# Causal mask of the row maxima as one bf16 product of 128 columns, and a reordered opening, in a four-layer transformer kernel

## The edit

The mask product now multiplies a bf16 identity with one bf16 mask block of 128 columns and is added to the diagonal block of the scores alone; before, it was an fp32r product of 256 columns. `tri`, `ones` and the raw ternary weights are kept in `gw` and `x3`, which are not yet used then. The five loads that the first products need (identity, `wq`, `wk`, `bq`, `bk`) come first and have a semaphore of their own; the other loads are awaited at places 20 and 22 or later. `q4` and `k4` are cleared on GpSimd. The ternary weights are made on VectorE at places 38 and 42. For the first sequence, chunks 1 and 3 of the split queries and keys use a second buffer (a part of `xhl`), and the first pair is loaded back directly behind the second chunk. `SIDE_AT` is empty, so `bank_of_step` always gives the bank of before.

```diff
-        identr = sb("identr", [P, P], F32R)
-        cmask = sb("cmask", [P, 3 * P], F32R)
+        identb = sb("identb", [P, P], BF16)
+        cmask = sb("cmask", [P, P], BF16)
...
+        FIRST_LOADS = [(ident[:], dram["ident"]), (wq[:], dram["wq"]), (wk[:], dram["wk"]), (bq[:], dram["bq"]), (bk[:], dram["bk"])]
...
+        SIDE_AT = ()
+        CLEAR_AT, SUM_AT, TERN_AT = 20, 38, 42
...
+        def bank_of_step(k):
+            return WVB if k in SIDE_AT else SCB
...
+        def pieces(b, n):
+            return xhl[:, :, 0, :] if b == 0 and n % 2 else raw[:]
+
+        def stored(eng, b, n):
+            if b == 0 and n % 2:
+                eng.wait_ge(first_stored, 16 * (n // 2 + 1))
+            else:
+                eng.wait_ge(split_stored, 16 * (n // 2 + 1) if b == 0 else 16 * (4 * b - 2 + n + 1))
...
         # sync
+            for dst, src in FIRST_LOADS:
+                sp.dma_start(dst, src).then_inc(first_loaded, 16)
...
-                if 0 <= r + 4 < UNITS and (r + 4) % MAXIMA == 0:
-                    pair = (r + 4) // MAXIMA
+                soon = b == 0 and r == CHUNK_AT[1] + 3
+                if soon or 0 <= r + 4 < UNITS and (r + 4) % MAXIMA == 0 and (b or r > 0):
+                    pair = 0 if soon else (r + 4) // MAXIMA
                     g = b * PAIRS + pair
-                    sp.wait_ge(split_stored, 64 * b + (32 if pair < NT else 64))
+                    for n in range(2 if pair < NT else 4):
+                        stored(sp, b, n)
...
-                        sp.wait_ge(const_v, 16)
+                        sp.wait_ge(cleared, 3)
...
         # gpsimd
+            g_.memset(q4[:].bitcast(F32), 0.0).then_inc(cleared, 1)
+            g_.memset(k4[:].bitcast(F32), 0.0).then_inc(cleared, 1)
+            g_.memset(tri, 0.0).then_inc(const_p, 1)
             g_.memset(mhalf[:], -0.5).then_inc(const_p, 1)
             g_.memset(eps[:], LN_EPS).then_inc(const_p, 1)
-            g_.memset(tri, 0.0).then_inc(const_p, 1)
             g_.memset(zero[:], 0.0).then_inc(const_p, 1)
             pool.wait_ge(const_p, 4)
-            g_.affine_select(out=tri[:, P:2 * P], in_=tri[:, P:2 * P], compare_op=ALU.is_ge, fill=MASKED, base=0,
+            g_.affine_select(out=tri, in_=tri, compare_op=ALU.is_ge, fill=MASKED, base=0,
                              pattern=[[-1, P]], channel_multiplier=1).then_inc(const_g, 1)
-            all_loaded(pool)
+            pool.wait_ge(cleared, 2)
             pool.wait_ge(const_g, 1)
+            g_.memset(k4[MROW:MROW + 1].bitcast(F32), 1.0).then_inc(cleared, 1)
+            pool.wait_ge(cleared, 3)
...
         # scalar
-            all_loaded(act)
-            a.activation(identr[:], ident[:], ACT.Copy).then_inc(const_a, 1)
+            act.wait_ge(first_loaded, 16 * len(FIRST_LOADS))
+            a.activation(identb[:], ident[:], ACT.Copy).then_inc(const_a, 1)
             act.wait_ge(const_g, 1)
             a.activation(cmask[:], tri, ACT.Copy).then_inc(const_a, 1)
...
         # vector
-            v.memset(q4[:].bitcast(F32), 0.0).then_inc(const_v, 1)
-            v.memset(k4[:].bitcast(F32), 0.0).then_inc(const_v, 1)
...
-            all_loaded(dve)
+            dve.wait_ge(first_loaded, 16 * len(FIRST_LOADS))
...
+            def ternary(b, r):
+                if b == 0 and r == CLEAR_AT:
+                    all_loaded(dve)
+                if b == 0 and r == SUM_AT:
+                    v.tensor_reduce(out=tsum[:, 0:1], in_=wt, axis=AX.XY, op=ALU.add,
+                                    apply_absolute_value=True).then_inc(tern_ready, 1)
+                if b == 0 and r == TERN_AT:
...
         # tensor
-            all_loaded(pe)
-            pe.wait_ge(const_v, 10)
-            mm(ps[:, 7, 0:1], ones, tsum[:, 0:1], start=True, stop=True).then_inc(absum_ps, 1)
-            pe.wait_ge(const_v, 16)
-            pe.wait_ge(const_a, 2)
-            pe.wait_ge(scaled_w, 2)
+            pe.wait_ge(first_loaded, 16 * len(FIRST_LOADS))
...
-                    mm(bank[:, columns - 2 * P:columns], identr[:], cmask[:, 0:2 * P] if qt else cmask[:, P:3 * P],
-                       start=False, stop=True).then_inc(mx_ps, 1)
+                    mm(bank[:, qt * P:(qt + 1) * P], identb[:], cmask[:], start=False, stop=True).then_inc(mx_ps, 1)
```

More of the change, by code:

```diff
@@ L143, in first_layers @@
         gates_out = sb("gates_out", [P, FH, 2, NT, E])
-        wt = pT[:, 0, 0:DK * D].rearrange("p (k n) -> p k n", k=DK)
-        ones = pT[:, 1, 0:P]
-        tri = pT[:, 2, 0:3 * P]
+        wt = x3[:, 0:DK, :]
+        ones = x3[:, DK, 0:P]
+        tri = gw[:, 0, 0:P]
         ps = ctx.enter_context(nc.psum_tensor("psA", [P, 8, BANK], F32))
         MXB, STB, OTB, MIDB, SCB, WVB = (0, 1), (2, 3), 4, 5, 6, 7
+        first_loaded = sem("first_loaded")
         loaded = sem("loaded")
+        cleared = sem("cleared")
+        tern_ready = sem("tern_ready")
         const_v = sem("const_v")
@@ L164, in first_layers @@
         split_stored = sem("split_stored")
+        first_stored = sem("first_stored")
         heads_loaded = [sem(f"heads_loaded{i}") for i in range(WINDOW)]
@@ L235, in first_layers @@
         block = ctx.enter_context(nc.Block())
-        LOADS = [(wq[:], dram["wq"]), (wk[:], dram["wk"]), (wv[:], dram["wv"]), (wo[:], dram["wo"]),
-                 (bq[:], dram["bq"]), (bk[:], dram["bk"]), (bv[:], dram["bv"].partition_broadcast(P)),
+        FIRST_LOADS = [(ident[:], dram["ident"]), (wq[:], dram["wq"]), (wk[:], dram["wk"]), (bq[:], dram["bq"]), (bk[:], dram["bk"])]
+        LOADS = [(wv[:], dram["wv"]), (bv[:], dram["bv"].partition_broadcast(P)), (wt, dram["wt"]), (wo[:], dram["wo"]),
                  (bo[:], dram["bo"].partition_broadcast(P)), (gamma[:], dram["gamma"].partition_broadcast(P)),
-                 (beta[:], dram["beta"].partition_broadcast(P)), (wt, dram["wt"]), (w1[:], dram["w1"]),
+                 (beta[:], dram["beta"].partition_broadcast(P)), (w1[:], dram["w1"]),
                  (wp[:], dram["wp"]), (wsel[:], dram["wsel"]), (cos[:], dram["cos"]), (sin[:], dram["sin"]),
                  (rank[:], dram["rank"].partition_broadcast(P)),
-                 (rscale[:], dram["route_scale"].partition_broadcast(P)), (ident[:], dram["ident"])]
+                 (rscale[:], dram["route_scale"].partition_broadcast(P))]
         def all_loaded(eng):
@@ L311, in heads_in @@
                         sp.dma_start(dram["qk"][which, :, c * P:(c + 1) * P, :].rearrange("a p t -> p a t"),
-                                     raw[:].bitcast(F32)).then_inc(split_stored, 16)
-                if 0 <= r + 4 < UNITS and (r + 4) % MAXIMA == 0:
-                    pair = (r + 4) // MAXIMA
+                                     pieces(b, n).bitcast(F32)).then_inc(first_stored if b == 0 and n % 2 else split_stored, 16)
+                soon = b == 0 and r == CHUNK_AT[1] + 3
+                if soon or 0 <= r + 4 < UNITS and (r + 4) % MAXIMA == 0 and (b or r > 0):
+                    pair = 0 if soon else (r + 4) // MAXIMA
                     g = b * PAIRS + pair
-                    sp.wait_ge(split_stored, 64 * b + (32 if pair < NT else 64))
+                    for n in range(2 if pair < NT else 4):
+                        stored(sp, b, n)
                     if g >= WINDOW:
@@ L363, in _ @@
                 sp.wait_ge(m_loaded[i], 16 * B * PAIRS // 2)
-            sp.wait_ge(split_stored, 64 * B)
+            sp.wait_ge(split_stored, 64 * B - 32)
+            sp.wait_ge(first_stored, 32)
             sp.wait_ge(gates_stored, 16 * B)
@@ L474, in middle @@
                 if r == OUT_AT[0]:
+                    if b == 0:
+                        all_loaded(pool)
                     pool.wait_ge(res_loaded, 16 * b + 16)
@@ L524, in project @@
                         act.wait_ge(chunk_ps, 4 * b + n + 1)
-                        if 4 * b + n:
-                            act.wait_ge(split_stored, 16 * (4 * b + n))
-                        a.activation(raw[:, 0, :], ps[:, OTB, :], ACT.Identity,
+                        if b == 0 and n >= 2:
+                            stored(act, 0, n - 2)
+                        elif b:
+                            stored(act, *divmod(4 * b + n - 1, 4))
+                            if b == 1 and n == 0:
+                                stored(act, 0, 2)
+                        a.activation(pieces(b, n)[:, 0, :], ps[:, OTB, :], ACT.Identity,
                                      bias=(bk if which else bq)[:, c:c + 1]).then_inc(hi_ready, 1)
@@ L630, in window @@
                             act.wait_ge(av1_ps, (e1 - RING1) // KV + 1)
-                        a.activation(p1T[:, e1 % RING1, :], ps[:, SCB, :], ACT.Exp, scale=ATT_SCALE).then_inc(exp1_ready, 1)
+                        a.activation(p1T[:, e1 % RING1, :], ps[:, bank_of_step(k), :], ACT.Exp, scale=ATT_SCALE).then_inc(exp1_ready, 1)
             def late(b, r):
@@ L663, in _ @@
             v.memset(ones, 1.0).then_inc(const_v, 1)
```

(47 more changed lines are left out.)

## What the kernel has to compute

```python
q = split_heads(x @ Wq + bq); k = split_heads(x @ Wk + bk); v = split_heads(x @ Wv + bv)
att = einsum('bhtd,bhsd->bhts', q, k) / sqrt(16)
att = where(causal, att, -inf)
o = softmax(att) @ v
y = o @ Wo + bo
x = layernorm(x + layernorm(y) * gamma + beta)
scale = maximum(mean(abs(weight)), EPS)
w_ternary = clip(round(weight / scale), -1, 1)
x = layernorm(x + x @ (w_ternary * scale).T)
x = layernorm(x + windowed_attention(x))
x = layernorm(x + expert_attention(x))
```

## Where the time went without the edit

| what | value |
|---|---|
| median time of 3 runs | 3295.21 us (3288.07 to 3296.4) |
| the profiled execution's own time | 3297.91 us |
| its span | 3296.2 us |
| PE busy | 3023.1 us (92%) |
| weight loads (PEld) busy | 2343.6 us (71%) |
| DVE busy | 2473.9 us (75%) |
| ACT busy | 1582.6 us (48%) |
| POOL busy | 1490.5 us (45%) |
| mean granted TensorE clock | 0.958 of full speed |

### Profiler output for the unedited kernel

How to read it: one execution, slowest core, us unless ns; L and a number is a source line. 1 busy time by engine, 2 the same in 40 slices (tenths; PEclk the granted TensorE clock), 3 DMA queues, 4 the chain that set the end, 5 groups by cost and what they waited for, 6 DMA issues and landing times. The chain is left out here.

```text
span 3296.2 us, 58442 instructions
## 1 busy us (share of the span) xinstructions
PE 3023.1 (92%) x15506; PEld 2343.6 (71%) x15506; DVE 2473.9 (75%) x6556; ACT 1582.6 (48%) x3806; POOL 1490.5 (45%) x2128
## 2 busy tenths in 40 slices
PE   5988989988876479999999999999999999999995
PEld 3555665656543268888888888888888888888884
DVE  4565676676553378888888888888888888888886
ACT  1456666667655234444444444444444444444444
POOL 0223343433332235555545545555555555555556
PEclk9999999999977589999999999999999999999998
DMA  3222212212100040111010110111010101011101
GB/s 96 87 70 70 69 54 80 78 54 68 45 23 23 26 174 25 38 55 38 25 67 26 38 56 37 38 54 38 25 63 29 38 25 67 25 38 54 38 36 66
DMA packets 61581, 169.71 MB, mean 51 GB/s; under 512 B 12432, under 2 KB 26128, under 8 KB 50704
## 3 DMA queue, kind: packets, MB, share of 16 engines
q1 hardware_dynamic: 61456, 168.28, 14.5%
HBM read 132.06 MB, written 35.65 MB: 51 GB/s over the span
## 5 line engine op out<-in xcount | busy, mean ns | idle before, releaser
L1553 PE MATMUL psB<-whl,cT 128*128 128x512 f32 x3120 | 777.0, 397 | 7.7 <-DVE vacc L1435 6.5
L1553 PE MATMUL psB<-whl,xhlB 128*128 128x512 f32 x3072 | 745.8, 392 | 0.3
L1553 PEld LDWEIGHTS psB<-whl,cT 128*128 128x128 f32 x3120 | 579.5, 188 | 146.2 <-DVE vacc L1435 10.3
L1553 PEld LDWEIGHTS psB<-whl,xhlB 128*128 128x128 f32 x3072 | 577.8, 188 | 128.4 <-DVE part L1431 1.7
L1363 ACT ACTIVATE weighted<-psB,go 128x256 f32<-128x256 f32 x1040 | 431.0, 470 | 384.7 <-PE psB L1553 379.4
L1317 POOL TENSOR_TENSOR total<-weighted 128x256 f32<-128x256 f32 x260 | 191.6, 737 | 854.5 <-ACT weighted L1363 820.4
L1435 DVE SCALAR_TENSOR_TENSOR vacc<-psB,gs,vacc 128x128 f32<-128x128 f32 x1536 | 435.5, 343 | 41.4 <-PE psB L1553 40.9
L723 DVE TENSOR_REDUCE nmx<-psA 128x1 f32<-128x128 f32 (+3 forms) x512 | 246.3, 485 | 286.7 <-PE psA L960 283.0
L1317 POOL TENSOR_TENSOR total<-total,weighted 128x256 f32<-128x256 f32 x520 | 400.8, 771 | 76.3 <-ACT weighted L1363 45.1
L1373 ACT ACTIVATE vhl<-vsum 128x128 fp32r<-128x128 f32 x256 | 79.6, 311 | 464.0 <-DVE vsum L1470 464.0
L548 ACT ACTIVATE pT<-psA 128x384 f32<-128x384 f32 (+1 forms) x384 | 199.7, 522 | 165.0 <-PE psA L983 135.0
(11 more groups left out here) (188 smaller groups left out, 5052.6 us busy)
## 6 DMA issues: line engine op xcount, KB each, us to landing
xhlB<-routed_input SPq DMA_DIRECT2D x65, 1024.0 KB, 4.8
stage<-in_wf SPq DMA_DIRECT2D x8, 2304.0 KB, 9.2
split_heads<-raw SPq DMA_DIRECT2D x32, 512.0 KB, 2.8
q<-split_heads SPq DMA_DIRECT2D x192, 64.0 KB, 2.2
k<-split_heads SPq DMA_DIRECT2D x192, 64.0 KB, 2.3
routed_input<-xhl SPq DMA_DIRECT2D x8, 1024.0 KB, 3.9
x_in<-in_x SPq DMA_DIRECT2D x8, 512.0 KB, 4.0
x<-in_x SPq DMA_DIRECT2D x8, 512.0 KB, 4.6
```

The costliest lines, as they stand in the source:

```text
L1553: last = mm(out, stationary(s), moving(m), start=(k == 0), stop=(k == n - 1))
```

## Timing with the edit

New time over old: 0.9964, so close to no change.

The changed kernel took 3283.74 us (median of 10 runs, 3277.63 to 3287.47) against 3294.72 us for the kernel before, measured beside it. The ratio is 0.9964, with a 95% interval of 0.9955 to 0.9973: 11 us or 0.36% less, outside the predicted range of 3242 to 3281 us.

The account below looks back on a forecast made before the run. TensorE was taken to set the first stage's pace, busy 178 of 200 us, with the second stage unchanged. 3295 less 13 us (opening) and 20 us (mask) gave 3262 us, range 3242 to 3281 us.

Parts of the forecast that it names:

- the opening: Start of the first stage: projections start about 10 us earlier, the first pair some 3 us earlier still; 13 us counted.
- the second term: Mask product in TensorE's queue: half the columns free 27 us over 512 products, of which 20 us counted after waits.
- GpSimd's clearing of two tiles: Opening, ahead of the mask copy on ScalarE: should last no longer than to 10 us, but could eat 3 us.
- unit price: Mask product: 256-column products start about 0.12 us apart in an unbroken row, so half the columns free about 0.05 us each.
- The share that passes through: Mask saving in the first stage: 20 of 27 us counted, the rest falling into waits such as ScalarE's exponential.
- The feared way to the other side: First stage: granted clock falls from 0.98 to 0.86, busy PE takes 70 us more, 3330 us; slower had chance 0.03.

## Review

### Why the prediction was wrong

I had forecast 3262 us, from 13 us for the opening (five loads first, ternary weights later, first pair loaded sooner) and 20 us for the shorter mask. The kernel became faster, as forecast, but by 11 us, a third of the sum. The step that failed is the second term, the mask.

**The main cause: the gain is the opening's, and the shorter mask freed almost no time in TensorE's queue.** With the new opening and the mask of before the kernel took 3278.1 us against 3296.4 (ratio 0.9947, 18.3 us less). With the new mask and the opening of before it took 3305.3 us (ratio 1.0023, 8.9 us more). Both together gave 0.9964, 11.0 us less, close to the sum of the two.

**The opening was sized too low: 13 us forecast, 18.3 us measured alone.** I had said that the first transpose would start about 10 us earlier, and the first pair 3 us earlier still. The first transpose moved from 19.1 to 7.1 us and the first score product from 45.1 to 29.2 us, 16 us. GpSimd's clearing of two tiles, which I feared would hold up the mask copy until 10 us, was done at 6.1 us. The mechanism was right: loads that are not needed yet, and VectorE's ternary weights, stood on the path, and both left it at no visible cost: in the trace of the changed kernel no engine's wait after 12 us ends with a constant load or with the ternary weights.

**The mask term was wrong in its unit price.** I had reasoned that products of 256 columns start about 0.12 us apart in an unbroken row, so 128 columns should take half of that. The traces show otherwise. Most mask products are followed by another product with a stationary tile of 128 fp32r columns, the transposed scores above all (320 of 464 in the changed kernel's trace between 80 and 900 us). What counts there is the time from the mask's start to the start of the product after the transposed scores. Where those scores stream 256 columns, it is 119 + 119 = 238 ns with a mask of 256 columns of fp32r, 39 + 202 = 241 ns with 256 columns of bf16, and 39 + 202 = 241 ns with 128 columns of bf16 (medians of the distances between starts). Half the columns, the same sum. Between the two bf16 masks every place can be compared with itself: of the 317 with transposed scores behind the mask and the full clock granted in both traces, 284 have the same sum within 10 ns. Where the product behind the mask has a narrow stationary tile, the saving is there: with the 8 columns of the transposed maxima behind it (51 of the 464) the two distances sum to 149 ns with 256 bf16 columns and 97 ns with 128, and with the 32 columns of the value tile (21 of the 464) to 219 and 166 ns. There is one exception: in front of the next score product of 384 columns, whose stationary tile has 128 columns, seven of ten places were some 50 ns shorter as well. That the number format is not the cause is shown by the bf16 mask of 256 columns, which took 3276.8 us, no more than the fp32r one. What would explain the common case is the weight load of the product behind: if its 128 columns take as long as 256 columns of stream, then behind a mask of 128 columns the rest of the load stands open. This reading fits both widths and both kinds of followers, but not the ten places; no run changed the weight load alone, so it is argued and not shown.

The Trainium skill, page "TensorE: Matmul & The Clock Gate", section "LDWEIGHTS (loading the stationary operand)", gives the time of a weight load as the stationary tile's columns divided by 1.2, in nanoseconds; for 128 columns that is an estimate of 107 ns, the time of 256 streamed columns at full clock. By that rule a mask of 128 columns can't hide the load behind it, and the equal sums of 241 ns agree. The traces record the load of a tile of 128 fp32r columns as longer, 193 to 209 ns at the mean of the score products' groups, but products with such tiles start 0.12 us apart all the same, so the recorded length does not decide it.

**A mask that is recorded shorter is not a gap closed.** The mask's own record went from 285 to 236 ns. The record of the product behind it grew (the 512-column transposed scores from 409 to 496 ns). The distance between the starts of two products that both kernels have is the measure.

The Trainium skill, page "Perfetto Trace Analysis", section "Tensor Engine Instruction (MATMUL, LD_WEIGHTS)", says that the end of a TensorE instruction is estimated by the profiler and not observed. The mask's record, 49 ns shorter where the distance over both products stayed, agrees.

**The share that passes through was also set too high.** I had taken 20 of 27 us, three quarters. With the mask product left out altogether, the 351 places between the 160th and the last of the 512 row maxima (the middle stretch) took 22.8 us less, 65 ns each, where about 126 ns had left the queue: a little over half. ScalarE's exponential then held TensorE for 35.7 us instead of 23.4 us between 200 and 850 us. Had the short mask freed 50 ns at each of 512 places, about 13 us would have come through, by this share; that is an estimate.

**Why the short mask costs several microseconds is only half settled.** With the new opening the kernel took 3276.8 us (bf16) and 3278.1 us (fp32r) with a wide mask in all sequences, 3276.1 us with the short one in the first two only, 3281.5 us with it in the other six, and 3283.7 us with it in all. As ratios to the kernel before these are 0.9942, 0.9947, 0.9945, 0.9957 and 0.9964, with intervals of 0.001 to 0.002 to each side; those of the short and the wide mask in all sequences overlap at their ends. In the middle stretch the changed kernel is not slower (637.7 us, against 638.7 and 639.4 us with the wide masks); 54 of its 351 places have a narrow tile behind the mask, which at 53 ns each is an estimate of 2.9 us of TensorE's queue. The loss lies in two other stretches of its trace, and both go with the granted clock. From the 64th to the 160th maximum (about 100 to 230 us in) the changed kernel took 133.8 us at a mean granted clock of 0.90, the one with 256 bf16 columns 125.6 us at 0.96; the stretches of the other kernels with a mask product lie between (127.8 to 131.5 us at 0.93 to 0.90). From the last maximum to the second stage it was 287.3 us at 0.71 against 283.6 us at 0.73. TensorE's clock was at its lower level, 1.2 GHz, for 27.3 against 10.2 us in the first of these stretches, and for 166.0 against 155.6 us in the second.

What stays open is whether the short mask lowers the clock. I had held that it does so in the first 200 us. The kernel with the short mask in the first two sequences only contradicts this: it took 128.2 us in that stretch, at 0.93, like the one with it in the other six. In the end of the stage the three kernels with the new opening and the wide mask in the late sequences took 283.3 to 283.6 us, and the two with the short one there 287.2 and 287.3 us; but the kernel before, with its wide mask, has the long tail too (287.0 us at 0.71). Each of these stretches is known from one execution of each kernel. So the clock explains where the time of these traces went; that the mask's width moved the clock is suggested by the mask alone being slower (1.0023, interval 1.0011 to 1.0034), not shown. Of the 5.6 us by which the trace of that kernel is longer, 2.7 us stand in the second stage, where there is no mask product and the clock was at its lower level no longer than before (45.6 against 46.4 us), so the clock is not the whole of it either.

**The feared way to the other side** was a fall of the clock to 0.86 in the whole stage. It did not come: the middle stretch kept 0.97. But a small piece of it goes with the some 6 us of the opening's 16 that were lost between the 64th and the 160th maximum: the clock was at its lower level there for 27.3 us, against 17.1 us in the kernel before.

### What to carry to other kernels

Before you price a shorter matmul by its columns, look at the product behind it: with the transposed scores and their stationary tile of 128 fp32r columns there, going from 256 to 128 streamed columns gave nothing, and in front of a tile of 8 or 32 columns it gave about 50 ns. Measure it from start to start over both products, not by the duration of one. In an opening, sort the loads by their first use and give the needed ones a semaphore of their own: here five of nineteen loads were enough to start 12 us earlier, and the other loads held nobody up at the places where they are now awaited.

### What the runs showed of the hardware that was not expected

VectorE's scaling of `wq`, 128 x 512 in fp32, took 0.43 us before and 2.85 us after, with the same operands. In the changed kernel it ran beside GpSimd's filling of one row of `k4`, and the two ended within 0.3 us of each other (timeline of the changed kernel):

```profile
6.97 2.65 POOL L474 MEMSET k<- 1x3072 f32 x1
...
7.06 2.85 DVE L704 TENSOR_SCALAR wq<-wq 128x512 f32<-128x512 f32 x1 [1.43 <-DMA bk<-in_bk]
```

It reads as if VectorE had been held until GpSimd was done, and the other kernels bear this out, as the order of the two starts differs among them. Where GpSimd's work started first, the scaling took 2.85 us, 2.88 us (no mask product) and 2.60 us (short mask in the last six sequences), and ended 0.3 us behind it each time. Where the scaling started first, it took 0.43 us (the wide mask in fp32r, the wide mask in bf16, and the short mask in the first two sequences). One of each, first with the short mask in the last six sequences, then with the wide bf16 mask:

```profile
7.18 2.65 POOL L474 MEMSET k<- 1x3072 f32 x1
7.52 2.60 DVE L704 TENSOR_SCALAR wq<-wq 128x512 f32<-128x512 f32 x1 [1.88 <-DMA bk<-in_bk]
...
6.63 0.43 DVE L704 TENSOR_SCALAR wq<-wq 128x512 f32<-128x512 f32 x1 [1.00 <-DMA bk<-in_bk]
7.34 2.65 POOL L474 MEMSET k<- 1x3072 f32 x1
```

The copy of the first transposes came in time all the same, at 10.10 us.

The weight load of the 128 x 128 identity takes half the time in bf16 (groups of weight loads by shape, 100 to 1180 us). Before:

```profile
L960 PEld LDWEIGHTS psA<-cmask,identr 128*128 128x128 f32 x460 | 90.1, 196 | 14.2 <-issue 6.2
```

and after:

```profile
L1000 PEld LDWEIGHTS psA<-cmask,identb 128*128 128x128 bf16 x447 | 44.2, 99 | 68.2 <-issue 47.6
```

These 97 ns at each mask product came back nowhere: the idle time in front of these loads grew from 14.2 to 68.2 us, and with the mask kept at 256 columns the kernel took 3276.8 us in bf16 and 3278.1 us in fp32r.
